# One extra identity product per step on TensorE in the first four edge passes

**Trace summary.** One profiled execution on the slowest core, in us unless ns is written; L12 is line 12 of the kernel. 1 busy time (PEld: TensorE's weight loads), 2 busy tenths in 40 slices (PEclk: granted clock), 3 DMA queues, 4 the chain that ended last, 5 costly groups with the idle time before them and its releaser, 6 DMA issues.

```text
span 3331.2 us, 47869 instructions
## 1 busy us (share of the span) xinstructions
PE 2339.9 (70%) x10427; PEld 1638.1 (49%) x10427; DVE 2261.2 (68%) x7861; ACT 983.7 (30%) x2684; POOL 2294.2 (69%) x2467
## 2 busy tenths in 40 slices
PE   3766766946776765777787635555578888888888
PEld 1433433824444433444454535554456666666677
DVE  3665555557777775777777834444466999999989
ACT  0655555400000003000000200000001777777743
POOL 3777776577777746777777277777733777777656
PEclk8788687967777687777767655555569999999999
DMA  5766666156666634666666134444413677776600
GB/s 153 209 192 194 198 198 192 53 169 176 178 177 178 179 107 122 170 180 181 183 177 174 33 94 107 109 108 106 103 49 96 198 193 196 194 196 194 192 18 29
DMA packets 291993, 496.07 MB, mean 149 GB/s; under 512 B 61465, under 2 KB 164398, under 8 KB 291721
## 3 DMA queue, kind: packets, MB, share of 16 engines
q0 software_dynamic: 106496, 288.31, 32.3%
q1 hardware_dynamic: 185225, 204.71, 20.3%
HBM read 434.20 MB, written 58.62 MB: 148 GB/s over the span
## 4 chain that ended last, share of the span: by engine, by line
PE 38%; issue 16%; DVE 15%; DMA 13%; POOL 12%; DVEq 3%; ACT 3%; SPq 1%; ACTq 0%; POOLq 0%
PE PS L1642 17%; POOL work L569 10%; DMA work<-t_z,srcK 6%; DMA work<-in_x,srcK 4%; PE PS L1571 4%; PE PS L1701 3%; PE PS L1729 2%; PE PS L1785 2%; DVEq L329 2%; PE PS L1673 2%; DVE ACC L1130 2%; DVE ACC L1233 1%; DMA t_hot<-M 1%; POOL rstd L493 1%; DVE junk L1173 1%
## 5 line engine op out<-in xcount | busy, mean ns | idle before, releaser
L569 POOL DMA_INDIRECT work<-t_z,srcK x1248 | 1220.7, 978 | 420.5 <-issue 274.2
L1642 PE MATMUL PS<-work,M 128*128 128x260 f32 (+2 forms) x2496 | 942.5, 510 | 480.3 <-DVE work L1101 258.0
L1642 PEld LDWEIGHTS PS<-work,M 128*128 128x128 f32 x2496 | 552.4, 276 | 636.8 <-issue 549.3
L569 POOL DMA_INDIRECT work<-t_kv,srcK x416 | 436.1, 1048 | 162.3 <-issue 96.0
L569 POOL DMA_INDIRECT work<-in_x,srcK x416 | 398.9, 959 | 173.4 <-issue 88.7
L1571 PE MATMUL PS<-work,M 128*128 128x256 f32 x832 | 322.3, 537 | 183.9 <-ACT work L1847 121.5
L1130 DVE TENSOR_TENSOR ACC<-ACC,PS 128x260 f32 (+2 forms) x1223 | 428.6, 350 | 18.2 <-issue 5.2
L1865 ACT ACTIVATE work<-PS,group_begins 128x4 f32<-128x4 f32 (+1 forms) x75 | 19.7, 262 | 1324.4 <-PE PS L1623 1324.4
L1101 DVE TENSOR_TENSOR work<-work 128x256 f32<-128x256 f32 x832 | 340.1, 409 | 2.9 <-ACT work L1871 2.6
L1571 PEld LDWEIGHTS PS<-work,M 128*128 128x128 f32 x832 | 191.3, 262 | 305.5 <-issue 142.7
L996 DVE TENSOR_TENSOR junk<-junk,work 128x64 f32<-128x64 f32 (+1 forms) x78 | 19.5, 250 | 425.1 <-DMA work<-t_z,srcK 425.1
(11 more groups left out here) (255 smaller groups left out, 3795.1 us busy)
## 6 DMA issues: line engine op xcount, KB each, us to landing
M<-t_hot SPq DMA_DIRECT2D x312, 256.0 KB, 2.9
work<-t_dhot SPq DMA_DIRECT2D x312, 128.0 KB
t_hot<-M SPq DMA_DIRECT2D x104, 256.0 KB, 4.3
work<-t_z,srcK POOLq DMA_INDIRECT x1248
work<-t_edge SPq DMA_DIRECT2D x208, 64.0 KB, 4.0
t_dhot<-work SPq DMA_DIRECT2D x104, 128.0 KB
work<-in_x,srcK POOLq DMA_INDIRECT x416, 4.2
work<-t_kv,srcK POOLq DMA_INDIRECT x416, 4.1
```

The lines of the kernel that those rows point to most:

```text
L569: pool.indirect_dma_start(out=slots[:, j, 0:width], out_offset=None, in_=table[:, :], in_offset=bass.IndirectOffsetOnAxis(ap=srcK[:, k:k + ...
L1642: mm(PS[k % 4][:, 0:cols], M[:, k % (4 * G), :], ring[:, k % RING[stage], 0:cols], start=True, stop=True)\
```

**Timings so far.**

| what | value |
|---|---|
| device time, median of 3 | 3335.78 us |
| profiled execution, its own time | 3333.31 us |
| its span in the trace | 3331.2 us |
| PE (TensorE) busy | 2339.9 us, 70% |
| PEld (TensorE weight loads) busy | 1638.1 us, 49% |
| DVE (VectorE) busy | 2261.2 us, 68% |
| ACT (ScalarE) busy | 983.7 us, 30% |
| POOL (GpSimd) busy | 2294.2 us, 69% |

**Computes.**

```python
# layer 0: weighted sum of neighbours, then a two-layer MLP
agg = segment_sum(edge_weight[:, None] * x[src], dst, N)
h = relu(((1 + eps) * x + agg) @ w1 + b1) @ w2 + b2
# layers 1 and 2 (two passes): graph attention, softmax over the edges of a node
z = x @ W                                  # 4 heads of 64 (pass L2b: 1 head of 64)
e = leaky_relu(es[src] + ed[dst])
ex = exp(e - segment_max(e, dst)[dst])
alpha = ex / segment_sum(ex, dst)[dst]
out = segment_sum(alpha * z[src], dst, N)
# layer 3: q.k attention over the edges, then a feed-forward block
scores = sum(q[dst] * k[src], -1) * scale + edge_weight * we + be
out = segment_sum(softmax_by_dst(scores) * v[src], dst, N)
x = layernorm(x + layer(x))                # after every layer
```

**Modification.** Ahead of the product of each step but the first four of a pass, TensorE now also multiplies the identity by the identity, repeated twice along the columns (128 rows, 256 columns, float32), into the bank that the step's own product then overwrites. In the attention passes the last 32 steps do without it. So that the bank is free, the wait for the sum of four steps before now stands ahead of the wait for the scaled rows (and, in L0, for the one-hot matrix). Pass L3 isn't touched.

```diff
+            def keep_busy(bank):
+
+                mm(bank[:, 0:2 * P], ident[:], ident[:].unsqueeze(1).to_broadcast([P, 2, P]), start=True, stop=True)
+
             def sum_edges():
 
                 for k in range(STEPS):
+                    if k >= 4:
+                        pe.wait_ge(sum_added.sem, sum_added.at("L0", k - 3))
+                        keep_busy(PS[k % 4])
                     pe.wait_ge(onehot_made.sem, onehot_made.at("L0", k + 1))
                     pe.wait_ge(row_scaled.sem, row_scaled.at("L0", k + 1))
-                    if k >= 4:
-                        pe.wait_ge(sum_added.sem, sum_added.at("L0", k - 3))
                     mm(PS[k % 4][:, 0:D], M[:, k % (4 * G), :], rows[:, k % RING["L0"], 0:D], start=True, stop=True)\
                         .then_inc(step_summed.sem, 1)
...
-                    pe.wait_ge(row_scaled.sem, row_scaled.at(stage, k + 1))
                     if k >= 4:
                         pe.wait_ge(sum_added.sem, sum_added.at(stage, k - 3))
+                        if k < STEPS - 2 * GS:
+                            keep_busy(PS[k % 4])
+                    pe.wait_ge(row_scaled.sem, row_scaled.at(stage, k + 1))
                     mm(PS[k % 4][:, 0:cols], M[:, k % (4 * G), :], ring[:, k % RING[stage], 0:cols], start=True, stop=True)\
                         .then_inc(step_summed.sem, 1)
```

**Forecast.** GpSimd's gathers were taken to bound the changed passes, so only pass ends could gain: 1 or 2 us in L1, as much in L2a, up to 5 us in L2b. In sum about 5 us less: 3331 us, range 3315 to 3352.

**After the run.** Change in run time: +0.21%.

With the extra products the kernel takes 3342.43 us (median of 19 runs, 3338.02 to 3349.46) against 3336.07 us (19 runs, 3328.51 to 3340.8): 6.4 us more, ratio 1.0021 with a 95% interval of 1.0014 to 1.0028. The profiled execution after has a span of 3341.8 us. These are lines of its page: busy time, and the slices of the span.

What follows compares the result with a forecast made beforehand.

Steps and rivals of the forecast that it cites:

- GpSimd's gathers set the pace: In the changed passes gathers bound the time: 16 make 20.9 us a group in L1, 20.0 us a group in L2b.
- a faster TensorE shortens nothing in the steady part: While gathers run, a higher TensorE clock saves no time; it is paid for only where no gather is left.
- the extra products fit into a group: In L1, 16 steps take 17.6 us instead of 8.8, plus about 2 us of softmax products: just under 20.9.
- the bound given: In L1 an extra product costs at most 0.55 us, so 16 steps take at most 17.6 us.
- The extra work fills the pause, which should keep the clock up, and stays off the path.: Extra products occupy TensorE's 6.96 us pause in a group of L1, hold its clock up and lengthen nothing.
- The gain at the ends of passes: Last 32 steps, without extra products: 1 or 2 us in L1, as much in L2a, up to 5 us in L2b.
- The end of L2b: Takes 35 us at clock 0.50 with VectorE at 25.2: up to 5 us gained if the clock is still up.
- a falling clock: At the end of L2b the last wait for rows may let the clock fall, against up to 5 us gained.
- The strongest other side: Cold starts and softmax hand-overs push groups past 20.9 us; 0.5 us in 52 groups of L1 and L2a: 26 us; slower 0.24.

**Why the prediction was wrong.**

**The main cause.** The change costs 6.4 us (ratio 1.0021, interval 1.0014 to 1.0028) because GpSimd's gathers in pass L2a run longer. VectorE scales the gathered rows with an operation that reads two operands from SBUF. A gather near whose start such a scaling begins is held up, to 1.34 us in one case, where an undisturbed one takes 0.945 us. With the extra products more scalings fall on that place: in L2a one began within the first 0.1 us of 64 to 68 of the 416 gathers, in three traces, against 41 and 44 in two traces without. What all gathers of L2a ran over their undisturbed length went from 20.9 to 26.5 us in the mean of these traces, and the gathers met so at their start went from 4.4 to 10.3 us. The likely reason is that VectorE now waits for TensorE inside the softmax (14.3 us in L2a at a point where it hadn't waited) and so does its scalings at other moments; that link was not isolated. With the products in L2a alone the ratio was 1.0025. With the scaling moved to ScalarE the kernel took 3297.5 us without and 3298.8 us with the products, and gathers took 950 ns in both.

The Trainium skill, on the page SBUF — State Buffer, section Who interferes with whom, says that a VectorE instruction with two SBUF inputs contends with a GpSimd instruction that reads SBUF, because its second input comes in by the read interface that the two share. The trace agrees in kind: L2a's gathers, which take their row numbers from SBUF, took 992 ns in the kernel before, beside VectorE's scaling with two SBUF inputs, and 950 ns with the scaling on ScalarE.

**What was right.** That GpSimd's gathers set the pace and that "a faster TensorE shortens nothing in the steady part": the idle time before a gather is 0.305 us before and after, and L2b took 519.7 us at clock 0.50 and 519.8 us at 0.74. That the extra products fit into a group held too: at full clock a step of L1 begins 0.99 us after the one before it (the bound given was 1.1), and in one group of L1 VectorE still waited 2.96 us for the rows. The clock rose from 0.74 to 0.91 in L1, between 700 and 1210 us of the trace.

**The step that failed.** "The extra work fills the pause, which should keep the clock up, and stays off the path." The last part failed: it rested on a gather of 1002 ns as a fixed size. That is a mean over undisturbed ones of 945 ns and held-up ones, and how many are held up depends on when VectorE scales. So the products lengthened the path without GpSimd ever waiting for TensorE. The pause, too, was not filled but cut from 6.96 to 3.29 us in one group of L1, and right after it the clock was granted 0.50. A hint was at hand: gathers took 945 ns in L2b against 992 and 1002 ns in L2a and L1. That alone did not point to VectorE, since the rows of L2b are also shorter (64 columns scaled instead of 256); with the scaling on ScalarE the long rows took 950 ns as well.

**The gain at the ends of passes.** The whole forecast gain, about 5 us, was expected where no gather is left. This term came out at zero: from the last gather of L1, L2a and L2b to the first of the next pass it takes 82.5, 80.9 and 134.0 us, after 82.5, 80.7 and 134.1 us before. The end of L2b, where most was hoped for, didn't have the higher clock for long: it was granted 1.00 for the 4 us in which the extra products stop, 0.73 in the next 4 us and 0.50 after that, with TensorE busy for 6.83 of 8 us on what is left of the last 32 steps. The prediction had named a falling clock as what could undo the gain, but for another reason, the wait for the last rows.

**The strongest other side.** The prediction saw it in a group that becomes longer than its gathers, by products at the low clock and by the points of the softmax where VectorE and TensorE wait for each other, 26 us. VectorE did wait there (14.3 us in L2a for a product that it had not waited for), but the idle time before a gather stayed at 0.305 us. The way to slower was another one.

**What stays open.** That VectorE's waits in the softmax are what moves the scalings is read from the trace and wasn't isolated. Nor is it known why L1, with the same products, shows no clear rise (its gathers ran over by 22.7 to 26.5 us without them, 26.1 and 26.8 us with). An unchanged pass scatters by 4 us between executions, so the rise in L2a rests on few traces, two without and three with the products; the times of whole runs bear it out (ratio 1.0025, interval 1.0016 to 1.0034, with the products in L2a alone). With the products in L0 and L2b alone the ratio was 1.0011 (0.9997 to 1.0024), and with half the columns 1.0009 (0.9998 to 1.002); neither can be told from no change.

**What to carry to other kernels.**

An engine that sets the pace may be slowed by work that it never waits for: compare the length of its instructions between stages, not only its idle time, before calling a change on another engine free. Where GpSimd's gathers set the pace, look first at what VectorE does when they start; moving the scaling to ScalarE, which had room, took 36 us off here (3333.6 to 3297.5 us), while raising TensorE's mean clock from 0.78 to 0.90 on top of that took nothing off (3298.8 us). Before paying for a higher clock, look for a stretch in which the others wait for TensorE; in the four passes changed here it bought no time.

**What the runs showed of the hardware.**

A gather is most sensitive at its beginning. In L1 of the kernel before, gathers in whose course a scaling began 0.2 to 0.5 us after the start ran over by 9 to 20 ns in the mean, those with one beginning at up to 0.1 us behind the start by 186 ns. Its end is sensitive too, but less: in L2a with the extra products, gathers that met a single scaling ran over by 1 ns when it began 0.35 to 0.65 us after their start (37 gathers) and by 44 ns when it began later (54 gathers). ScalarE's scaling of the same rows left the gathers at 950 ns. VectorE's scaling by a column in L2b left them at 945 ns; it reads one tensor and a column, and it is shorter (0.27 instead of 0.41 us), and no run separates the two.

Work alone didn't bring TensorE's clock up at once. Near the end of L2b it was busy without a gap from 2432 to 2444 us (4.00 of 4.00 us in three stretches), and the clock was granted 0.50, 0.50 and 0.63; in the group of L1 it went from 0.50 to 1.00 within 6 us of the first extra product. And after 3.29 us of idle time in that group the first product took 1.19 us, where it later took 0.68 us.
